# Turning the second normalised input by 32x32 blocks and transfers, in a two-batch order

## What was changed

From batch 3 on, TensorE no longer transposes `h1`. ScalarE writes `h1` with the feature half outermost; VectorE transposes each 32x32 block of it into `h1x` (`turn_h1`); sixteen transfers of 32 partitions by 128 elements put the blocks on their partitions in `h1t` (`spread_h1`); VectorE and GpSimd make the high and low parts from `h1t` with strided access. `h1t_s` gets two buffers. The loop over single batches becomes a loop over pairs of batches with an own order of work for each of the two, on all engines; ScalarE moves 13 of 16 heads' transposed probabilities of a pair out of PSUM, VectorE 3 (before: 5 and 3 of 8). SyncE keeps all the transfers of before, in another order. The start and the end are written out anew in the same manner.

```diff
-        h1 = sb("h1", [P, C, D])
+        h1 = sb("h1", [P, K, C, P])
+        h1x = sb("h1x", [P, 4, K * C * 32])
         h1t = sb("h1t", [P, K, N])
-        h1t_s = sb("h1t_s", [P, 2, K, N], f32r)
+        h1t_s = sb("h1t_s", [P, 2, 2, K, N], f32r)
...
+        turned = lambda ap: ap.rearrange("p k (c a j) -> p a (k c) j", c=C, j=32)
+        spread = lambda ap: ap.rearrange("p k n -> p (k n)").rearrange("p (a s j) -> p a s j", a=4, j=32)
...
+            def stack_part(b, j, done):
+
+                p = b.slot(2)
+                for t in range(2):
+                    wait(sp, qk_lo[t], b.count(1, done))
+                wait(sp, qk_mm, b.count(H, 2 * j + 2 - 2 * H))
+                for r in range(4):
+                    src = qk_s[HD * j:HD * (j + 1), p, :, :, :].rearrange("p t s n -> p (t s) n")
+                    q_part, k_part = r % 2, 2 + r // 2
+                    sp.dma_start(
+                        qk_st[HD * r:HD * (r + 1), p, :, j, :].bitcast(f32),
+                        src[:, q_part:k_part + 1:k_part - q_part, :].bitcast(f32),
+                    ).then_inc(stacked[p][j], 16)
+
+            def spread_h1(b):
+
+                wait(sp, h1_turned, b.count(1, -2))
+                wait(sp, h1t_lo, b.count(1, 0))
+                to = h1t[:, :, :].rearrange("p k n -> p (k n)")
+                for a in range(4):
+                    for q in range(4):
+                        sp.dma_start(to[32 * q:32 * (q + 1), P * a:P * (a + 1)],
+                                     h1x[32 * a:32 * (a + 1), q, :]).then_inc(h1t_in, 16)
...
-            def step(b, n):
-                if has(n, -2):
-                    store(b.plus(-2))
-                if has(n, 5):
-
-                    nxt = b.plus(5)
-                    wait(sp, h0_lo, nxt.count(1, -3))
-                    if n is not None and n <= 2:
-                        wait(sp, xb_ready, nxt.count(1, -3))
-                    load_x(nxt)
-                if has(n, 2):
-                    stack(b.plus(2))
...
+            def pair(b):
+                stack_part(b, 2, 1)
+                stack_part(b, 3, 1)
+                spread_h1(b.plus(2))
+                stack_part(b.plus(1), 0, 1)
+                stack_part(b.plus(1), 1, 1)
+                stack_part(b.plus(1), 2, 1)
+                stack_part(b.plus(1), 3, 1)
+                next_x(b.plus(6))
+                spread_h1(b.plus(3))
+                next_x(b.plus(7))
+                store(b.plus(-3))
+                stack_part(b.plus(2), 0, 1)
+                stack_part(b.plus(2), 1, 1)
+                store(b.plus(-2))
...
+            def h1t_low_part(b):
+
+                wait(pool, h1t_hi, b.count(1, 1))
+                rest(turned(h1t_of(b)[:, LO]), spread(h1t), turned(h1t_of(b)[:, HI]), h1t_lo)
...
+            def turn_h1(b):
+
+                wait(dve, h1_ready, b.count(1, 1))
+                wait(dve, h1t_in, b.count(256, -3 * 256))
+                nc.vector.transpose(h1x[:, :, :].rearrange("p b (s j) -> p b s j", j=32),
+                                    h1[:, :, :, :].rearrange("p k c (b j) -> p b (k c) j", j=32)).then_inc(
+                    h1_turned, 1)
+
+            def h1t_high_part(b, done):
+
+                wait(dve, h1t_in, b.count(256, -2 * 256))
+                wait(dve, v_mm, b.count(1, -1))
+                for t in range(2):
+                    wait(dve, qk_proj[t], b.count(1, done))
+                nc.vector.tensor_copy(turned(h1t_of(b)[:, HI]), spread(h1t)).then_inc(h1t_hi, 1)
...
-                    if h == 0 and has(n, 2):
-
-                        if has(n, -2):
-                            wait(pe, x2_ready, b.count(1, -1))
-                        else:
-                            wait(pe, qk_full[1], b.count(1, 2 - H1T_FROM_PSUM))
-                        transpose_h1(b.plus(2))
```

More of the change, by code:

```diff
@@ new lines, in lead_out @@
+            def lead_out():
+                b = Batch(25)
+                stack_part(b, 2, 1)
+                stack_part(b, 3, 1)
+                spread_h1(b.plus(2))
+                stack_part(b.plus(1), 0, 1)
+                stack_part(b.plus(1), 1, 1)
+                stack_part(b.plus(1), 2, 1)
+                stack_part(b.plus(1), 3, 1)
+                next_x(b.plus(6))
+                spread_h1(b.plus(3))
+                store(b.plus(-3))
+                stack_part(b.plus(2), 0, 1)
+                stack_part(b.plus(2), 1, 1)
+                store(b.plus(-2))
+                b = Batch(27)
+                stack_part(b, 2, 1)
+                stack_part(b, 3, 1)
+                spread_h1(b.plus(2))
+                stack_part(b.plus(1), 0, 1)
+                stack_part(b.plus(1), 1, 1)
+                stack_part(b.plus(1), 2, 1)
+                stack_part(b.plus(1), 3, 1)
+                spread_h1(b.plus(3))
+                store(b.plus(-3))
+                stack_part(b.plus(2), 0, 1)
+                stack_part(b.plus(2), 1, 1)
+                store(b.plus(-2))
+                b = Batch(29)
+                stack_part(b, 2, 1)
+                stack_part(b, 3, 1)
+                stack_part(b.plus(1), 0, 1)
+                stack_part(b.plus(1), 1, 1)
+                stack_part(b.plus(1), 2, 1)
+                stack_part(b.plus(1), 3, 1)
+                store(b.plus(-3))
@@ L298, in _ @@
             fill()
-            steps(step)
+            lead_in()
+            for m in range(1, 12):
+                pair(Batch(2 * m + 1))
+            lead_out()
             drain()
@@ L396, in fill @@
             def fill():
[L397 to L402, removed]
+                u0, u1, u2, u3, u4, u5, u6, u7 = (Batch(u) for u in range(0, 8))
+                power(u0, 0, h0_f)
+                scaled(u0, 0)
+                shifted(u1, 0)
+                power(u1, 0, h0_f)
+                scaled(u1, 0)
                 w0_low_part()
@@ L465, in drain @@
-            def drain():
[L466 to L473, removed]
+                shifted(u1, 1)
+                power(u1, 1, h1_ready)
@@ new lines, in fill @@
+                scaled(u1, 1)
+                add_c(u1)
+                shifted(u3, 0)
+                add_b0(u2)
+                power(u3, 0, h0_f)
+                scaled(u3, 0)
+                shifted(u2, 1)
+                power(u2, 1, h1_ready)
+                scaled(u2, 1)
+                add_b0(u3)
+                shifted(u4, 0)
+                add_b0(u4)
+                add_c(u2)
+                power(u4, 0, h0_f)
+                low_part(u2, h1t_of(u2), h1t, h1t_hi, v_mm, h1t_lo)
@@ new lines, in drain @@
+            def drain():
+                u22, u23, u24, u25, u26, u27, u28, u29, u30, u31 = (Batch(u) for u in range(22, 32))
+                low_part(u26, yt_s, yt, yt_hi, out0_mm, yt_lo)
+                add_c(u25)
+                shifted(u28, 0)
+                power(u28, 0, h0_f)
+                scaled(u28, 0)
+                h1t_low_part(u25)
+                low_part(u27, h0_s, h0, h0_hi, yt_mm, h0_lo)
+                add_b0(u28)
+                shifted(u26, 1)
+                power(u26, 1, h1_ready)
+                scaled(u26, 1)
+                qk_low_part(u25, 0)
+                low_part(u22, attn_s, attn, attn_hi, out1_mm, attn_lo)
+                qk_low_part(u25, 1)
+                low_part(u27, yt_s, yt, yt_hi, out0_mm, yt_lo)
+                shifted(u29, 0)
+                power(u29, 0, h0_f)
+                scaled(u29, 0)
+                h1t_low_part(u26)
+                add_c(u26)
+                low_part(u28, h0_s, h0, h0_hi, yt_mm, h0_lo)
+                add_b0(u29)
+                low_part(u23, attn_s, attn, attn_hi, out1_mm, attn_lo)
+                shifted(u27, 1)
+                power(u27, 1, h1_ready)
+                scaled(u27, 1)
+                qk_low_part(u26, 1)
+                qk_low_part(u26, 0)
+                low_part(u28, yt_s, yt, yt_hi, out0_mm, yt_lo)
+                add_c(u27)
+                shifted(u30, 0)
+                power(u30, 0, h0_f)
+                scaled(u30, 0)
+                h1t_low_part(u27)
+                low_part(u29, h0_s, h0, h0_hi, yt_mm, h0_lo)
+                add_b0(u30)
+                shifted(u28, 1)
+                power(u28, 1, h1_ready)
+                scaled(u28, 1)
+                qk_low_part(u27, 0)
+                low_part(u24, attn_s, attn, attn_hi, out1_mm, attn_lo)
+                qk_low_part(u27, 1)
+                low_part(u29, yt_s, yt, yt_hi, out0_mm, yt_lo)
+                shifted(u31, 0)
+                power(u31, 0, h0_f)
+                scaled(u31, 0)
+                h1t_low_part(u28)
+                add_c(u28)
+                low_part(u30, h0_s, h0, h0_hi, yt_mm, h0_lo)
+                add_b0(u31)
+                low_part(u25, attn_s, attn, attn_hi, out1_mm, attn_lo)
+                shifted(u29, 1)
+                power(u29, 1, h1_ready)
+                scaled(u29, 1)
+                qk_low_part(u28, 1)
```

(368 more changed lines are left out.)

1363 lines of the change are left out of this document (870 added, 493 removed).

## The program it belongs to

```python
h = jnp.maximum(_layernorm(x), 0.0)
x = x + (einsum('nm,bmd->bnd', adj, h) @ w0 + b0)
h = jnp.maximum(_layernorm(x), 0.0)          # "h1"
q, k, v = h @ Wq + bq, h @ Wk + bk, h @ Wv + bv     # 8 heads of 32
scores = q @ k.T / sqrt(32) + (1 - adj) * -1e9
x = x + (softmax(scores) @ v) @ Wo + bo
```

## Where the time went without the edit

| | |
|---|---|
| time, median of 3 runs | 556.69 us (556.64 to 558.06) |
| the profiled execution, its own time | 557.44 us |
| span of its profile | 555.6 us |
| TensorE matmul busy | 545.5 us (98%) |
| VectorE busy | 489.1 us (88%) |
| ScalarE busy | 488.0 us (88%) |
| GpSimd busy | 397.3 us (71%) |
| DMA, mean | 156 GB/s, queue 1 at 67.2% of 16 engines |
| granted TensorE clock, mean | 0.998 |

### Its profile

One profiled execution on the slowest core, in us unless ns is written; L12 is line 12 of the kernel. 1 busy time (PEld: TensorE's weight loads), 2 busy tenths in 40 slices (PEclk: granted clock), 3 DMA queues, 4 the chain that ended last, 5 costly groups with the idle time before them and its releaser, 6 DMA issues.

```text
span 555.6 us, 17368 instructions
## 1 busy us (share of the span) xinstructions
PE 545.5 (98%) x5084; PEld 505.7 (91%) x5084; DVE 489.1 (88%) x1981; ACT 488.0 (88%) x1546; POOL 397.3 (71%) x510
## 2 busy tenths in 40 slices
PE   7899999999999999999999999999999999999997
PEld 6888999999999999999999999999999999999985
DVE  4788988889888889888889888889888889888997
ACT  4689989889898889899989899889889889898994
POOL 5876777787787787787777787777777787775410
PEclk9999999999999999999999999999999999999999
DMA  6188668667667766768766668765768666667771
GB/s 196 42 182 194 146 157 189 140 153 169 152 153 175 161 150 151 170 151 189 153 161 146 157 150 186 174 144 139 163 150 181 151 162 151 154 139 173 152 181 69
DMA packets 53117, 86.87 MB, mean 156 GB/s; under 512 B 10272, under 2 KB 12064, under 8 KB 53024
## 3 DMA queue, kind: packets, MB, share of 16 engines
q1 hardware_dynamic: 53024, 85.76, 67.2%
HBM read 10.23 MB, written 8.39 MB: 34 GB/s over the span
## 4 chain that ended last, share of the span: by engine, by line
PE 93%; ACT 2%; DVE 2%; issue 1%; DMA 1%; POOL 0%; SPq 0%; DVEq 0%; POOLq 0%
PE d_ps L1169 47%; PE pt_ps L1235 20%; PE s_ps L1223 12%; PE o_ps L1254 10%; PE d_ps L1195 2%; DMA xt<-in_x_dram 1%; ACT probs L998 1%; PE d_ps L1242 1%; ACT h L949 0%; PE s_ps L1298 0%; DVE st L564 0%; PE o_ps L1169 0%; PE s_ps L1169 0%; DVE x L586 0%; ACT probs_t L1008 0%
## 5 line engine op out<-in xcount | busy, mean ns | idle before, releaser
L998 ACT ACTIVATE probs<-s_ps,nmax 128x256 f32<-128x256 f32 x512 | 237.8, 483 | 8.2 <-DVE nmax L610 4.6
L610 DVE CUSTOM_DVE_ANT_0 s_ps<-s_ps,far 128x256 f32<-128x256 f32 x512 | 205.5, 447 | 33.6 <-PE s_ps L1223 32.2
L1235 PE MATMUL pt_ps<-ident,probs 128*128 128x128 f32 x1024 | 148.5, 273 | 0.4 <-ACT probs_t L1008 0.3
L1008 ACT ACTIVATE probs_t<-pt_ps 128x512 f32<-128x512 f32 x160 | 98.1, 615 | 26.0 <-PE pt_ps L1235 25.1
L1235 PEld LDWEIGHTS pt_ps<-ident,probs 128*128 128x128 f32 x1024 | 117.1, 140 | 2.3 <-ACT probs L998 1.2
L1223 PE MATMUL s_ps<-qk_st 128*128 128x256 f32 x512 | 113.9, 306 | 0.0
L998 ACT ACTIVATION_READ_ACCUMULATOR probs<-s_ps,nmax 128x1 f32 x512 | 110.4, 216 | 0.0
L319 POOL TENSOR_TENSOR attn_s<-attn,attn_s 128x512 fp32r<-128x512 f32 x31 | 43.4, 1398 | 65.0 <-DVE attn_s L535 65.0
L1223 PEld LDWEIGHTS s_ps<-qk_st 128*128 128x128 f32 x512 | 78.0, 191 | 12.2 <-issue 11.1
L319 POOL TENSOR_TENSOR qk_s<-qk_f,qk_s 128x512 fp32r<-128x512 f32 x60 | 77.6, 1294 | 14.6 <-DVE qk_s L547 14.6
L610 DVE DVE_READ_ACCUMULATOR2_ANT nmax<- 128x1 f32 x512 | 71.2, 139 | 0.0
(11 more groups left out here) (126 smaller groups left out, 1021.9 us busy)
## 6 DMA issues: line engine op xcount, KB each, us to landing
qk_st<-qk_s SPq DMA_DIRECT2D x512, 128.0 KB, 2.5
xt<-in_x_dram SPq DMA_DIRECT2D x32, 256.0 KB, 3.2
out_dram<-x SPq DMA_DIRECT2D x31, 256.0 KB, 2.9
adj_nat<-in_adj_dram SPq DMA_DIRECT2D x1, 256.0 KB, 2.9
w_in<-in_L_gnn_weight_dram SPq DMA_DIRECT2D x1, 256.0 KB, 5.1
w_in<-in_L_gnn_Wk_dram SPq DMA_DIRECT2D x1, 256.0 KB, 6.8
w_in<-in_L_gnn_Wq_dram SPq DMA_DIRECT2D x1, 256.0 KB, 7.0
w_in<-in_L_gnn_Wv_dram SPq DMA_DIRECT2D x1, 256.0 KB, 7.2
```

The lines of the kernel that those rows point to most:

```text
L610: last = nc.vector.tensor_tensor_reduce(bank[:, c, :], bank[:, c, :], far[:, c, :], 1.0, BIG, ALU.add, ALU.min, nmax[:, b.slot(2), h, c:c ...
L998: last = nc.scalar.activation(probs[:, h % 4, c, :], s_ps[h % S_BANKS][:, c, :], ACT.Exp, bias=nmax[:, b.slot(2), h, c:c + 1], scale=-1.0, ...
L1008: nc.scalar.activation(probs_t[:, b.slot(2), h, :, :], pt_ps[h % 2][:, :, :], ACT.Copy).then_inc(pt_out[h % 2], 1)
L1235: last = nc.tensor.transpose(pt_ps[h % 2][:, d, P * c:P * (c + 1)], probs[:, h % 4, c, P * d:P * (d + 1)], ident[:, :])
```

## A guess before measuring

TensorE bounds the kernel before; after the change SyncE's transfer queue was expected to. Sixteen more transfers a turn add 68 to 152 us over 29 turns, giving 624 to 708 us; 685 us was predicted, range 615 to 720.

## Timing with the edit

New time over old: 1.4868, so slower.

The kernel after takes 827.19 us (826.29 to 832.11) beside 556.70 us before. The ratio is 1.4868 (95% interval 1.4805 to 1.4931): 270.5 us slower, and 107 us above the top of the predicted range.

The account below looks back on a forecast made before the run.

Parts of the forecast that it names:

- SyncE had about 5.2 us free in a turn of 16.67 us, and sixteen more transfers do not fit: SyncE's queue: a full turn needs about 11.5 of 16.67 us; sixteen added transfers need 7.5 or 10.4 us.
- the two prices that the prediction had read from the trace: SyncE time per transfer: 0.47 us for a 0.2 KB transfer with its gap, 0.65 us for a stacking transfer, held likelier.
- The queue's turn would be 19.0 to 21.9 us, which adds 68 to 152 us in 29 turns: SyncE's queue: sixteen transfers at 0.47 or 0.65 us lengthen the 16.67 us turn, giving 624 to 708 us.
- The other engines would idle, so the block transpose, the copies and the evictions would cost nothing of their own: TensorE, VectorE and ScalarE: idle beside SyncE's queue, so 32x32 transpose, strided copies and moved evictions add 0 us.
- TensorE would win 12.8 us for the 29 batches without transposes, if nothing else held the turn: TensorE: four transposes fewer per turn save 0.44 us, 12.8 us over 29 batches, giving 544 us if nothing else held.
- The strongest way to the other side: SyncE's queue: transfers under 0.3 us each fit the free 5.2 us; TensorE stays bound, near 545 us; faster: chance 0.06.

## Looking back

### Why the direction was right and the time too low

685 us were predicted, with a range of 615 to 720, and 827.2 us measured. The main cause of the slowdown is the number of transfers that one engine must issue in turn. SyncE needs about 0.65 us for each, whatever its size between 16 and 128 KB, and the change raises them from 18 to 34 per turn of one batch. With the sixteen new transfers replaced by one that moves the same 256 KB and leaves the blocks on their partitions, the kernel took 563.2 us instead of 827.2; with sixteen transfers that nothing reads added to the kernel before, it took 734.1 us instead of 556.4.

- **SyncE had about 5.2 us free in a turn of 16.67 us, and sixteen more transfers do not fit.** Right. Sixteen took 10.1 to 11.2 us, at the upper of the two prices that the prediction had read from the trace (0.47 and 0.65 us). The Trainium skill, page "Perfetto Trace Analysis", section "What 'DMA-bound' means", has a kernel bound by the DMA sequencer show as solid DMA slices on the issuing engine's track, and says that large descriptors are what matter then. The trace agrees on the solid track: with the unread transfers the queue's rows follow each other with 0.04 to 0.1 us between them. On the remedy the number of transfers decided here: eight of the double row length took 5.0 to 6.2 us for the same bytes, about 0.65 us each as before.
- **The queue's turn would be 19.0 to 21.9 us, which adds 68 to 152 us in 29 turns.** Too low, though by the smaller part of the miss. With the unread transfers the turn was 22.8 us, because single transfers took over 1 us instead of 0.6 now and then, and 28 turns added 178 us.
- **The other engines would idle, so the block transpose, the copies and the evictions would cost nothing of their own.** This step failed. It took the queue to be always full and put the wait of the queue itself at nothing. The queue was not always full: a turn in the kernel after takes 25.8 us. The new transfers need a batch that VectorE has turned; that batch needs score and projection work; that work needs stacking transfers issued earlier in the same queue. From the landing of a stacking transfer to the next new transfer it takes 10.4 and 8.8 us in the pair that was read. The queue, which issued in order, had other transfers for 6.7 us of each and stood in front of the new ones for the rest, 3.7 and 2.1 us. With the new transfers fed from a constant tile, so that they need not wait for the turn, the kernel took 759.0 us: the stand costs 68 us. It does so only beside a full queue: with one transfer in place of sixteen the queue stood there 66.3 us in all, and a turn took 16.5 us.
- **TensorE would win 12.8 us for the 29 batches without transposes, if nothing else held the turn.** The gain does not appear even with the queue relieved. With one transfer in place of sixteen the kernel was 1.1% slower than before (ratio 1.0111, 1.0090 to 1.0131). A turn there took 16.5 us, against 16.7 before and 16.2 for TensorE's work alone. TensorE's busy time fell by 4.6 us instead of 12.8, and its idle time rose from 10.1 to 20.5 us, 4.4 us of the rise in the first 60 us. So the rest of the change, the new order with its longer way for the normalised input, eats the gain by itself. Which part of it does so stays open.
- **The strongest way to the other side was that short transfers might be issued in under 0.3 us.** The trace refutes it: the shortest of the 464 took 0.507 us, the median 0.591.

In sums: 178 us of the 270.5 are the queue's own need, as measured with 28 turns of unread transfers; a 29th turn would add about 6. The stand for the turned batch is 68 us. Some 18 us are left over. The turns let about 12 of them be estimated: 23.2 us with the stand taken away beside 22.8 with the unread transfers, in 29 turns. Why the queue's rows are longer there stays open, as does the rest. A lower granted clock of TensorE (0.863 on average) goes with the slowdown but is not its main cause: with the stand taken away the kernel was 68 us faster at nearly the same clock (0.879), and with work added to keep TensorE busy through two stands per pair the clock rose to 0.937 and the time fell by only 5 us, to 822.1 us, which is not clear of noise. That added work lifted the clock behind one of the two stands alone, so a share of the low clock in the other is not excluded.

### What to carry to other kernels

Count the transfers that one engine issues in a turn and price each by its row on that engine's queue (here 0.6 us and 0.04 us of gap): this is an engine with a budget like any other, though it never shows as busy on the page. The Trainium skill, page "DMA: Bandwidth & Descriptors", section "Rules for kernel authors", says to coalesce many small transfers and that one under 64 KB is mostly overhead; here sixteen of 16 KB in each of 29 batches cost 264 us more than one of 256 KB. Where a new transfer waits for data that itself depends on transfers behind which it stands in the same queue, add to the queue's own need the part of that way which the transfers issued in between do not fill (here 8.8 or 10.4 us less 6.7). A full queue and a waiting one are different bounds, and they add up only when the queue has no room left in its turn.

### What was not expected of the hardware

The issue time hardly follows the size: transfers within SBUF took a median of 0.591 us for 16 KB and 0.598 us for 128 KB, and one of 256 KB took 0.53 us. The rows of the first two (shortest, median and longest in ns):

```profile
L278 SPq DMA_DIRECT2D h1t<-h1x x464: 507/591/1689, 60.2 to 788.1; - x155
L266 SPq DMA_DIRECT2D qk_st<-qk_s x448: 585/598/1723, 90.4 to 776.7; - x150
```

The Trainium skill, page "DMA: Bandwidth & Descriptors", section "Issuing engines are not separate DMA queues", calls the time to initiate a DMA usually small relative to the DMA itself. For the 16 KB transfers here it was 0.59 us of a median 1.8 us from issue to landing, and since one engine issues them one after another, the sixteen took about 10.5 us where one lands in 1.8.

VectorE's transpose of 128 x 512 float32 in 32x32 blocks took a median of 711 ns, and the strided copy out of `h1t` 427 ns beside 419 ns for the plain one before: the block-wise access itself cost next to nothing.
